# Gated cross-attention block: key and query weights by halves, freely chosen score banks, the last band by lanes, the gate mix scaled off GpSimd, and a new order of work

## The diff under test

The key and query weights are stored by output half and each is loaded in two transfers of 128 KB. The order of transfers becomes x, first key half, context, first query half, cols, second key half, second query half. The two warming matmuls ahead of the queries go. The scores of a half lie in any two banks of a table in place of two fixed pairs of banks, and all other bank tables are new. The maxima signal by lane in place of by half. The last group's band is cut by halves of two lanes, one half on GpSimd and one on VectorE, in place of by chunks on GpSimd; the band of group 5 is now all on GpSimd. GpSimd no longer scales the step for the gate mix: VectorE does it for chunk (0, 1) and ScalarE for (1, 1), and VectorE also adds the latter. Each engine's order of work is new.

```diff
-        w = {n: sb(f"weight_{n}", [P, FC, D]) for n in W_IN}
+        HALVED = ("k", "q")
+        w = {n: sb(f"weight_{n}", [P, FC, FC, P] if n in HALVED else [P, FC, D]) for n in W_IN}
...
-            return bank(PAIR * (h % 2) + l)
+            return bank(SCORE_BANK[h][l])
...
+            def load_half(n, f):
+                sp.dma_start(w[n][:, f], W_IN[n][:, f]).then_inc(half_loaded[n][f], 16)
...
-            load_weight("k")
+            load_half("k", 0)
             sp.dma_start(ctx_in[0][:], ctx_t[0]).then_inc(ctx_loaded[0], 16)
+            load_half("q", 0)
             sp.dma_start(cols[:], cols_in).then_inc(cols_loaded, 16)
-            load_weight("q")
+            load_half("k", 1)
+            load_half("q", 1)
...
             store(0, 0)
+            store(0, 1)
             store(1, 0)
-            store(0, 1)
...
-                pe.wait_ge(w_loaded["k"], 16)
+                pe.wait_ge(half_loaded["k"][f], 16)
...
-                pe.wait_ge(w_loaded["q"], 16)
+                pe.wait_ge(half_loaded["q"][f], 16)
...
+                if n == GROUPS - 1:
+                    for half in range(PAIR):
+                        pe.wait_ge(band_done[n][half], 1)
...
             keep_warm(WARM_UPS)
-            pe.wait_ge(w_loaded["k"], 16)
+            pe.wait_ge(half_loaded["k"][0], 16)
             keep_warm(WARM_BEFORE_KEYS)
             keys(0, 0)
             x_transposed(0)
             keys(0, 1)
-            keep_warm(WARM_BEFORE_QUERIES)
             queries(0, 0)
             queries(0, 1)
+            pe.wait_ge(k_placed[0][0][1], 1)
             scores_whole(0)
...
+            pe.wait_ge(max_done, 31)
             pe.wait_ge(exp_done, 20)
             shifted_whole(5)
+            heads_transposed(0, 1)
+            pe.wait_ge(maxt_done[6], 1)
+            values(1, 1)
+            pe.wait_ge(exp_done, 21)
+            att_transposed(0, 0)
             max_transposed(7)
-            heads_transposed(0, 1)
+            att_transposed(0, 1)
+            pe.wait_ge(exp_done, 22)
+            shifted_whole(6)
+            pe.wait_ge(v_copied[1][1], 1)
+            project_out(0, 0, 0)
+            project_out(0, 0, 1)
+            project_out(0, 1, 0)
+            project_out(0, 1, 1)
             pe.wait_ge(maxt_done[7], 1)
-            att_transposed(0, 0)
-            pe.wait_ge(exp_done, 21)
-            shifted_whole(6)
-            pe.wait_ge(exp_done, 22)
+            pe.wait_ge(exp_done, 23)
+            pe.wait_ge(x2_done, 1)
+            shifted_whole(7)
+            pe.wait_ge(exp_done, 24)
             over_keys(4)
-            att_transposed(0, 1)
-            pe.wait_ge(att_done[0][0], 1)
-            pe.wait_ge(exp_done, 23)
-            shifted_whole(7)
-            pe.wait_ge(exp_done, 24)
             over_keys(5)
-            project_out(0, 0, 0)
-            pe.wait_ge(heads_t_done[4], 1)
-            project_out(0, 1, 0)
-            project_out(0, 0, 1)
-            pe.wait_ge(exp_done, 26)
+            x2_transposed(0, 0)
+            pe.wait_ge(x2_done, 2)
             heads_transposed(1, 0)
-            project_out(0, 1, 1)
+            pe.wait_ge(x2t_done[0][0], 1)
             over_keys(6)
             over_keys(7)
+            pe.wait_ge(exp_done, 26)
             att_transposed(1, 0)
             heads_transposed(1, 1)
-            project_out(1, 1, 0)
-            x2_transposed(0, 0)
+            x2_transposed(0, 1)
+            ffn_gate(0, 0)
             att_transposed(1, 1)
             project_out(1, 0, 0)
-            pe.wait_ge(x2_done, 2)
-            x2_transposed(0, 1)
+            pe.wait_ge(x2t_done[0][1], 1)
+            project_out(1, 1, 0)
             project_out(1, 0, 1)
+            project_out(1, 1, 1)
             ffn_keys(0, 0)
-            project_out(1, 1, 1)
-            pe.wait_ge(x2t_done[0][0], 1)
-            ffn_gate(0, 0)
+            pe.wait_ge(tanh_done, 1)
             ffn_keys(0, 1)
-            pe.wait_ge(x2t_done[0][1], 1)
             ffn_gate(0, 1)
+            x2_transposed(1, 0)
+            ffn_values(0, 0)
+            pe.wait_ge(x2_done, 3)
+            x2_transposed(1, 1)
             pe.wait_ge(relu_done, 2)
-            x2_transposed(1, 0)
-            pe.wait_ge(x2_done, 4)
-            ffn_values(0, 0)
-            x2_transposed(1, 1)
             ffn_values(0, 1)
+            pe.wait_ge(x2t_done[1][0], 1)
+            ffn_keys(1, 0)
+            ffn_gate(1, 0)
+            pe.wait_ge(y_done, 1)
+            ffn_keys(1, 1)
+            pe.wait_ge(x2t_done[1][1], 1)
+            ffn_gate(1, 1)
             pe.wait_ge(tanh_done, 2)
-            ffn_keys(1, 0)
-            pe.wait_ge(x2t_done[1][1], 1)
-            ffn_gate(1, 0)
-            pe.wait_ge(relu_done, 3)
-            ffn_keys(1, 1)
-            pe.wait_ge(x2t_done[1][0], 1)
-            ffn_gate(1, 1)
             ffn_values(1, 0)
+            pe.wait_ge(y_done, 2)
             ffn_values(1, 1)
...
+            def step_scaled(b, c):
+                here = slice(c * P, (c + 1) * P)
+                act.wait_ge(step_done[b][c], 1)
+                for f in range(FC):
+                    last = nc.scalar.activation(mix_r[b][:, f, here], step[b][:, f, here], ACT.Copy,
+                                                scale=cols[:, MU_R + f:MU_R + f + 1])
+                last.then_inc(mix_r_scaled[b][c], 1)
...
             act.wait_ge(cols_loaded, 16)
             x_transposed_out(0, 1)
-            keys_out(0, 0, 0)
-            act.wait_ge(k_placed[0][1][0], 1)
-            keys_out(0, 1, 1)
             queries_out(0, 0, 0)
             queries_out(0, 0, 1)
-            act.wait_ge(q_placed[0][1][0], 1)
+            queries_out(0, 1, 0)
             queries_out(0, 1, 1)
+            keys_out(1, 0, 0)
+            keys_out(1, 0, 1)
             values_out(0, 0)
             act.wait_ge(rows_loaded, 16)
             nc.scalar.activation(gate[:], rows[:, 0:2], ACT.Tanh).then_inc(gate_done, 1)
...
             tanh(0, 1)
             x2_transposed_out(1, 1)
+            step_scaled(1, 1)
             relu(1, 0)
+            squared(1, 0)
             tanh(1, 0)
-            squared(1, 0)
             relu(1, 1)
             squared(1, 1)
...
-            def maxima(h):
+            def maxima(h, l):
                 n, half = divmod(h, 2)
+                j = PAIR * half + l
                 dve.wait_ge(mask_done, 3)
                 dve.wait_ge(scores_ready, h + 1)
                 if h >= 2:
-                    dve.wait_ge(max_done, h - 1)
-                for l in range(PAIR):
-                    for c in range(C):
-                        j = PAIR * half + l
-                        last = nc.vector.tensor_tensor_reduce(out=masked[:, h % 2, l, c, :],
-                                                              in0=score_bank(h, l)[:, c * BAND:(c + 1) * BAND],
-                                                              in1=mask[:, c, :], op0=ALU.add, op1=ALU.max, scale=1.0,
-                                                              scalar=MASKED, accum_out=row_max[:, n, j, c:c + 1])
+                    dve.wait_ge(max_done, PAIR * (h - 2) + l + 1)
+                for c in range(C):
+                    last = nc.vector.tensor_tensor_reduce(out=masked[:, h % 2, l, c, :],
+                                                          in0=score_bank(h, l)[:, c * BAND:(c + 1) * BAND],
+                                                          in1=mask[:, c, :], op0=ALU.add, op1=ALU.max, scale=1.0,
+                                                          scalar=MASKED, accum_out=row_max[:, n, j, c:c + 1])
                 last.then_inc(max_done, 1)
...
-            def in_window(n, c):
-                here = probs[n][:, :, c, :]
+            def in_window_half(n, half):
+                here = probs[n][:, PAIR * half:PAIR * (half + 1)].rearrange("p j c q -> p j (c q)")
                 dve.wait_ge(limit_done, 1)
-                dve.wait_ge(exp_done, exps_until(2 * n if 2 * n < MIXED else 2 * n + 1))
-                nc.vector.tensor_tensor(here, here, limit[:, c, :].unsqueeze(1).to_broadcast([P, LANES, BAND]),
-                                        ALU.min).then_inc(band_done[n][c], 1)
+                dve.wait_ge(exp_done, exps_until(2 * n + half))
+                nc.vector.tensor_tensor(here, here, limit[:].rearrange("p c q -> p (c q)").unsqueeze(1)
+                                        .to_broadcast([P, PAIR, C * BAND]), ALU.min).then_inc(band_done[n][half], 1)
...
+            def mix_gate_sum(b, c):
+                here = mix_r[b][:, :, c * P:(c + 1) * P]
+                dve.wait_ge(mix_r_scaled[b][c], 1)
+                nc.vector.tensor_tensor(here, here, x2t[b][:, :, c * P:(c + 1) * P], ALU.add).then_inc(mix_r_done[b][c], 1)
+            def step_scaled(b, c):
+                here = slice(c * P, (c + 1) * P)
+                dve.wait_ge(step_done[b][c], 1)
+                for f in range(FC):
```

(271 more changed lines are left out.)

53 lines of the change are left out of this document (7 added, 46 removed).

## What the kernel has to compute

```
x = x + tanh(g_xattn[0]) * attention(layernorm(x), ctx, ctx)   # x, ctx: (16, 256, 256)
x = x + tanh(g_ffn[0])   * ffn(layernorm(x))

attention: q, k, v = split into 16 heads of 16 (input @ W.T + b)
  scores = q k^T / 4, kept where |i - j| <= 64, otherwise -inf
  softmax(scores) @ v, heads joined, @ Wo.T + bo
ffn: x_prev = x shifted by one token (zero first)
  xr = mu_r * x + (1 - mu_r) * x_prev;  xk = mu_k * x + (1 - mu_k) * x_prev
  sigmoid(xr @ W_r.T) * (relu(xk @ W_k.T)**2 @ W_v.T)
```

## Where the time went without the edit

| | |
|---|---|
| median time | 68.78 us (68.49 to 68.88) |
| profiled execution | 69.43 us |
| its span on the slowest core | 67.3 us (66.0 to 67.3 over the cores) |
| TensorE (PE) busy | 57.8 us, 86% |
| VectorE (DVE) busy | 45.1 us, 67% |
| GpSimd (POOL) busy | 37.1 us, 55% |
| ScalarE (ACT) busy | 31.6 us, 47% |
| chain that ended last | PE 57%, DVE 11%, POOL 10%, DMA 9% |

### One profiled run, no edit

How to read it: one execution, slowest core, us unless ns; L and a number is a source line. 1 busy time by engine, 2 the same in 40 slices (tenths; PEclk the granted TensorE clock), 3 DMA queues, 4 the chain that set the end, 5 groups by cost and what they waited for, 6 DMA issues and landing times.

```text
span 67.3 us, 1713 instructions; the slowest of 8 cores (66.0 to 67.3 us)
## 1 busy us (share of the span) xinstructions
PE 57.8 (86%) x576; PEld 41.0 (61%) x576; DVE 45.1 (67%) x209; ACT 31.6 (47%) x74; POOL 37.1 (55%) x76
## 2 busy tenths in 40 slices
PE   5992299999999779986999999999889998997900
PEld 1330187687765647665747765686567977896700
DVE  0054026789998997979794959339899955980360
ACT  5300026652347886445796387640643563255200
POOL 4018300499970009854756837996724997799200
PEclk9999999999999999999999999999999999999999
DMA  0693999910000000000000000000000000002024
GB/s 0 207 214 114 283 344 250 347 39 0 10 5 2 2 0 2 0 12 2 10 0 2 12 0 7 0 0 10 0 0 0 0 0 0 0 0 78 0 96 138
DMA packets 2552, 3.68 MB, mean 55 GB/s; under 512 B 432, under 2 KB 1136, under 8 KB 2544
## 3 DMA queue, kind: packets, MB, share of 16 engines
q1 hardware_dynamic: 2544, 3.58, 18.5%
HBM read 3.02 MB, written 0.52 MB: 53 GB/s over the span
## 4 chain that ended last, share of the span: by engine, by line
PE 57%; DVE 11%; POOL 10%; DMA 9%; issue 4%; ACT 3%; SPq 1%; POOLq 0%
PE ps L201 11%; PE ps L237 10%; DMA ctx_in<-ctx_t 9%; PE ps L294 9%; PE ps L195 9%; DVE masked L770 6%; PE ps L245 5%; POOL mix_r L1018 4%; PE ps L321 4%; PE ps L306 3%; POOL step L1011 2%; POOL mix_r L1022 2%; PE ps L314 2%; PE ps L215 2%; DVE k_rows L740 1%
## 5 line engine op out<-in xcount | busy, mean ns | idle before, releaser
L770 DVE CUSTOM_DVE_ANT_0 masked<-ps,mask 128x192 bf16<-128x192 f32 x64 | 18.5, 354 | 2.1 <-issue 1.6
L957 POOL TENSOR_SCALAR_AFFINE_SELECT probs<-probs 128x256 f32<-128x256 f32 (+1 forms) x15 | 7.8, 518 | 11.5 <-ACT probs L592 9.8
L237 PE MATMUL ps<-k_rows,q_rows 32*128 32x192 f32 x128 | 11.3, 343 | 1.7 <-DVE row_max L770 1.7
L245 PE MATMUL ps<-q_rows,k_rows 32*128 32x192 f32 x128 | 11.3, 344 | 0.0
L237 PEld LDWEIGHTS ps<-k_rows,q_rows 32*128 32x128 f32 x128 | 8.2, 184 | 4.9 <-DVE row_max L770 3.6
L592 ACT ACTIVATE probs<-ps 128x384 f32<-128x384 f32 x20 | 8.6, 488 | 4.4 <-PE ps L245 4.4
L960 POOL TENSOR_SCALAR_AFFINE_SELECT probs<-probs 128x512 f32<-128x512 f32 (+1 forms) x15 | 8.7, 579 | 0.0
L245 PEld LDWEIGHTS ps<-q_rows,k_rows 32*128 32x128 f32 x128 | 8.2, 184 | 0.6 <-issue 0.5
L967 POOL TENSOR_SCALAR var<-mv 128x1 f32<-128x1 f32 (+1 forms) x6 | 1.5, 256 | 9.4 <-DVE mv L725 8.6
L294 PE MATMUL ps<-probs,v_aug 128*32 128x192 f32 x128 | 6.4, 331 | 0.1
L195 PE MATMUL ps<-ctx_in,weight_k 128*128 128x256 f32 x16 | 4.2, 386 | 2.6 <-DMA ctx_in<-ctx_t 2.6
(11 more groups left out here) (75 smaller groups left out, 107.0 us busy)
## 6 DMA issues: line engine op xcount, KB each, us to landing
x_in<-x SPq DMA_DIRECT2D x2, 256.0 KB, 4.6
ctx_in<-ctx_t SPq DMA_DIRECT2D x2, 256.0 KB, 6.4
out<-result SPq DMA_DIRECT2D x4, 128.0 KB, 1.8
weight_k<-w_k SPq DMA_DIRECT2D x1, 256.0 KB, 3.1
weight_q<-w_q SPq DMA_DIRECT2D x1, 256.0 KB, 6.0
weight_v<-w_v SPq DMA_DIRECT2D x1, 256.0 KB, 7.2
weight_o<-w_o SPq DMA_DIRECT2D x1, 256.0 KB, 7.4
weight_kf<-w_kf SPq DMA_DIRECT2D x1, 256.0 KB, 7.3
```

What stands on the lines that cost most here:

```text
L237: return nc.tensor.matmul(score_bank(h, l)[:, c * BAND:(c + 1) * BAND], q_rows[b][lane, f, e, c * P:(c + 1) * P], k_rows[b][lane, f, e, c ...
L245: return nc.tensor.matmul(shifted_bank(x, l)[:, c * BAND:(c + 1) * BAND], k_rows[b][lane, f, e, c * P:(c + 1) * P], q_rows[b][lane, f, e, ...
L770: last = nc.vector.tensor_tensor_reduce(out=masked[:, h % 2, l, c, :], in0=score_bank(h, l)[:, c * BAND:(c + 1) * BAND], in1=mask[:, c, :] ...
L957: nc.gpsimd.affine_select(out=tile[:, :, 0:first], in_=tile[:, :, 0:first], compare_op=ALU.is_ge, fill=fill, base=HALF if c == 0 else 0, p ...
```

## Measured

New time over old: 0.988, so faster.

The kernel after took 68.1 us (median; 67.84 to 68.33 in four of its five runs), against 68.88 us for the kernel before on the same chip. The ratio is 0.988, with a 95% interval of 0.984 to 0.993: 0.8 us faster.

What follows compares the result with a forecast made beforehand. TensorE was taken to bound the kernel almost everywhere, idling about 2.9 us after 8 us. Gains of 0.6 + 0.5 + 0.3 = 1.4 us, less 0.3 us, gave 68.78 - 1.1 = 67.7 us, range 66.5 to 68.9.

Steps and rivals of the forecast that it cites:

- What bounds the kernel: Whole kernel from 8.0 us on: TensorE is busy for 53.2 us and idles for only about 2.9 us.
- The start: Up to the first scores: context about 0.4 us earlier, warming matmuls 0.43 us, later halves costing 0.2 us; 0.6 us gained.
- The warming term: Ahead of the queries: removing two warming matmuls takes 0.43 us off the chain.
- The term of the halves: Loads at the start: context about 0.4 us earlier, against perhaps 0.2 us of waiting for later second key and query halves.
- The earlier context: First key product: with only half the key weight (128 KB) ahead of it, the context lands about 0.4 us earlier.
- The middle: TensorE's 1.7 us of waits for VectorE's row maxima: about a third, 0.5 us, taken back.
- The third: Row maxima waits: some evictions moved from VectorE to ScalarE help, with free banks and lane signals, to win 0.5 us.
- The end: Gate mix near the end: scaling moved off GpSimd, sum on VectorE; gain capped near 0.3 us by TensorE's 0.4 us wait.
- about half: Gate mix near the end: on ScalarE, with the sum on VectorE, about half of GpSimd's 1.64 us scaling time.
- an order that fits worse: Whole kernel: some 0.3 us taken off the 1.4 us of gains for new orders of work.
- Behind the last matmul: After the last matmul: nothing changes.
- The strongest way to a slower time: Between 36 and 57 us: products, last band and sums behind busy engines open gaps of 2 us, giving 69.5 us.

## Looking back

### Why the prediction was right, and where its terms were wrong

The direction and the range held: 67.7 us was forecast, 66.5 to 68.9 given, and 68.1 measured. The gain was 0.8 us where 1.1 were forecast. The main cause of the gain is that TensorE waits less for the row maxima. From the first score to the end of the last it took 23.56 us before and 22.85 after, on nearly every core alike, and its waits there fell from 1.69 to 0.47 us. The removal of two warming matmuls gave another 0.4 us. The halved loads took that back, and on the slowest core more than that. Some 0.5 us more came behind the last matmul, where the prediction expected nothing. The total came out near the forecast partly by luck: a term with the wrong sign and a gain that was not foreseen offset each other.

**What bounds the kernel: right.** The prediction said that TensorE idles for only 2.9 us after 8 us, so no more than part of this can be won. From the first score to the last matmul its idle time on core 1 fell from 2.81 to 2.16 us, and the time from 51.50 to 50.94 us. The waits for other engines fell by more, from 2.67 to 1.73 us, but pauses too short to be listed as waits grew from 0.1 to 0.4 us in their place. What makes these pauses wasn't looked into.

**The start, 0.6 us forecast: the step that failed.** The prediction took 0.4 us for a context that lands earlier, 0.4 us for the warming matmuls, and 0.2 us of loss for later second halves. The warming term is right: 4.52 us from first key product to first scores became 4.12 with whole loads. The term of the halves, 0.2 us of gain on balance, is wrong in sign. Loaded by halves alone in the old kernel, the weights made it 0.9% slower (1.006 to 1.013), and put whole into the new kernel they gave 67.27 us, a ratio to the old kernel of 0.975 where the change as made had 0.988. The earlier context is uncertain: the first key product started at 6.94 us in the mean when the halves came alone, against 6.95, but with the new order at 6.40 to 6.85 us in five kernels with halves, against 6.88 with whole loads. Some of that could not be used: in the kernel after, two cores with an early first product then waited 0.9 and 0.5 us for VectorE's normalised x. The second key half was issued at 3.11 us where the whole weight had gone out at 1.23, as the second of all transfers, and it landed in the kernel's slowest core at 9.62 us, 1.2 us after TensorE wanted it. The mean core loses 0.43 us by the halves, but the slowest core 0.7 to 0.8 us, because each core waits for a different time and the slowest sets the result. The prediction priced the later issue at 0.2 us for all cores alike, and not as the worst of eight. Whether the halving or the order of transfers costs this isn't separated, as both were undone together.

**The middle, 0.5 us forecast: right in place and about in size, wrong in one reason.** The stretch of the scores gave 0.7 us. The prediction named three reasons: free banks, signals by lane, and evictions moved off VectorE. The third is refuted for the pair tested: two key evictions of half a microsecond each, put back on VectorE, left the stretch at 22.85 us and the ratio at 0.987. Signals by lane are needed: with both lanes signalled together and all else as in the new kernel, the time was 70.91 us, 3.0% above the old kernel, and first score to last matmul took 54.04 us. That is what they are worth to the new order, which waits for single lanes; in the old order they weren't tried. What share the banks have apart from the signals and the order is not settled, as the three were made for each other.

**The end, 0.3 us forecast: wrong.** GpSimd's scaling, 1.64 us on the old chain, is gone from it. On ScalarE it took 0.69 us, so "about half" was near. But the stretch from the last score to the last matmul grew from 27.95 to 28.09 us. With the last gate mix put back on GpSimd, and all else as in the new kernel, first score to last matmul took 50.90 us in its one run, where it had been 50.95. The prediction rightly capped the gain by TensorE's wait of 0.4 us, and did not see that the next wait stood right behind it: the last key product, which waits 0.2 us for VectorE's key mix. It had also set 0.3 us aside for an order that fits worse, and this came in the same stretch: a new wait of 0.7 us for GpSimd's band of the last group. That wait is read from the trace alone; a kernel with the band as before wasn't run.

**The sum.** In the mean of the cores: first score to last matmul -0.57 us, the warming matmuls -0.40 and the halves +0.43 make -0.54 us, and the measured mean span fell by 0.74 us, from 66.17 to 65.43.

**Behind the last matmul, nothing forecast: overlooked.** The other 0.2 us of the span lie here: it ended 3.2 to 3.3 us after the last matmul before, and 3.0 to 3.2 us after. The stores go out in another order there: the old kernel issued three of its four within 1 us after the last matmul, the new one two. A further 0.3 to 0.4 us lie outside the span, as much as the 0.3 us by which the slowest core's span itself fell (66.54 to 66.25). The device time was longer than the longest span by 2.1 to 2.2 us in the mean of the old kernel's runs (1.8 to 2.4), and by 1.8 us in all four runs of the new one. It was 2.0 to 2.4 us where only the loads were changed, and 1.7 to 1.9 us in every variant of the new kernel. In the old kernel's trace one transfer of 16 KB on the instruction queue starts over 1 us after the span's end on every core, and the new kernel's has none there. Neither the stores nor this transfer was isolated, so the cause stays open. On the slowest core the terms are -0.57, -0.40, +0.7 to +0.8, -0.2 and -0.3 to -0.4 us, some -0.7 to -0.9 us in all, and 0.8 us were measured.

**The strongest way to a slower time.** The prediction named gaps of 2 us between 36 and 57 us. One gap of 0.7 us came, on GpSimd's band of the last group, and the time fell.

### What to carry to other kernels

When a weight is split so that its first part arrives sooner, price the later issue of the second part by the worst core. Here it went out 1.9 us later, the first key product started anywhere from 5.67 to 7.22 us over the eight cores, and a kernel timed by its slowest core paid 0.7 to 0.8 us. Issuing the second part right behind the first may avoid this; it wasn't tried. When a step is moved off a slow engine near the end, look for the wait that stands second, since the gain is capped by it and not by the step's length: 1.64 us on the chain were worth nothing. Count what lies behind the last matmul too: half a microsecond changed there unasked. Where two engines hand work back and forth, signal as finely as the consumer can use; in an order built on single signals, delaying one of every two cost 3.1 us here, while a microsecond more work for the producer cost nothing.

### What the hardware showed that was not expected

GpSimd was slowed beside VectorE in the new band of the last group. The timelines of core 1 of the kernel after, VectorE first and GpSimd second (start us, us, engine line op out<-in xcount):

```profile
44.98 0.99 DVE L808 TENSOR_TENSOR probs<-probs,limit 128x768 f32<-128x768 f32 x1
```

```profile
44.48 0.68 POOL L1011 TENSOR_SCALAR_AFFINE_SELECT probs<-probs 128x512 f32<-128x512 f32 x1
45.12 1.00 POOL L1008 TENSOR_SCALAR_AFFINE_SELECT probs<-probs 128x128 f32<-128x128 f32 x1
46.08 0.58 POOL L1011 TENSOR_SCALAR_AFFINE_SELECT probs<-probs 128x256 f32<-128x256 f32 x1
46.62 0.40 POOL L1008 TENSOR_SCALAR_AFFINE_SELECT probs<-probs 128x256 f32<-128x256 f32 x1
46.98 0.29 POOL L1011 TENSOR_SCALAR_AFFINE_SELECT probs<-probs 128x128 f32<-128x128 f32 x1
```

GpSimd took 1.00 us for 128 elements per partition while VectorE ran an operation with two inputs from SBUF, and 0.29 us for as many when it didn't. So some 0.7 us of GpSimd's time on the chain to the 0.7 us wait seem to come from its partner's half of the same band. The kernel before had the same at its band of group 5, on core 1, VectorE first and GpSimd second:

```profile
39.70 1.07 DVE L785 TENSOR_TENSOR probs<-probs,limit 128x768 f32<-128x768 f32 x1
```

```profile
39.92 1.34 POOL L960 TENSOR_SCALAR_AFFINE_SELECT probs<-probs 128x512 f32<-128x512 f32 x1
41.80 0.63 POOL L960 TENSOR_SCALAR_AFFINE_SELECT probs<-probs 128x512 f32<-128x512 f32 x1
```

There TensorE had no wait for it, and the change moved the meeting to where it has one. The Trainium skill, page "SBUF — State Buffer", section "Who interferes with whom", says that a VectorE instruction with two SBUF inputs contends with a GpSimd instruction that reads SBUF. By that rule the traces agree: 1.00 us beside 0.29, and 1.34 beside 0.63.

The transfers at the start are issued by one engine, one about every 0.47 us (1.24, 1.70, 2.16, 2.63, 3.11 us on core 1), so each transfer added ahead of another delays its issue by that much, however small it is.

And TensorE's granted clock did not need the two warming matmuls: without them it stood at 0.99 to 1.00 in the mean of every core in four of five runs, the upper level of 2.4 GHz.
